# Two transformer layers on one core: shared expert around the routed slots, narrow softmax steps, and head norms in four lane groups

## The edit

The head norms' sums lie on four groups of 32 partitions, one per 128 tokens, so square root and reciprocal work on 128 partitions by 128, and the matmuls into and out of them are four with 128 columns for each one of 512. Tiles 2 and 3 are no longer stored and reloaded: the shared expert runs tile 3 first, from SBUF, with the sort between its products, then tiles 0 and 1 (reloaded during layer 0), and tile 2 after the routed slots. Rows of tiles 2 and 3 are scattered from SBUF, and the last four experts' weights are loaded once tile 3 is done and stored. In narrow attention steps VectorE subtracts the maxima into SBUF, and ScalarE takes one exponential over all eight heads.

```diff
+        SHARED = (3, 0, 1, 2)
+        pooled_of = [A.chunk(8, 2), over("w_proj"), A.pooled, streams[1].pooled]
+        x1_of = [A.chunk(17, 2), over("w_g"), A.x, streams[1].x]
+        x2_of = [A.chunk(17, 2), over("w_g"), A.chunk(17, 2), streams[1].x]
+        rows_of = [A.rows(15), A.rows(13), A.pooled_rows, streams[1].pooled_rows]
...
@@ SyncE, after the first pair
-            pair_out(PAIRS - 1, False)
...
-            shared_in(0)
-            shared_in(1)
+            for u in (0, 1):
+                sp.wait_ge(pe_proj.sem, pe_proj.at(PAIRS - 1, 1, u))
+            for tile in (0, 1):
+                fetch(x1_of[tile], x1_dram, tile, ffn_in[tile])
+                fetch(rows_of[tile], rows_dram, tile, rows_got[tile])
...
-            for e in range(5, EXPERTS):
-                sp.dma_start(expert_w[:, e, :], dram["expert_w"][e]).then_inc(late_expert_in.sem, 16)
...
+            for j in (0, 1, 2):
+                tile = SHARED[j]
+                sp.wait_ge(x2_ready.sem, x2_ready.at(j, 1))
+                keep(x2_dram, tile, x2_of[tile], x2_stored[tile % 2])
+                if j == 0:
+                    sp.wait_ge(x2_stored[1].sem, x2_stored[1].at(1, 0))
+                    sp.wait_ge(last_scattered.sem, 2 * NS * 16)
+                    sp.wait_ge(sort_dve.sem, ORDER_STEPS)
+                    for e in range(5, EXPERTS):
+                        sp.dma_start(expert_w[:, e, :], dram["expert_w"][e]).then_inc(late_expert_in.sem, 16)
...
@@ GpSimd, scatter
-            for t in range(TILES):
-                pool.wait_ge(rows_got[t % 2].sem, rows_got[t % 2].at(t // 2, 16))
+            for t in (3, 0, 1, 2):
+                if t < 2:
+                    pool.wait_ge(rows_got[t].sem, rows_got[t].at(0, 16))
+                else:
+                    pool.wait_ge(pool_rows_ready.sem, pool_rows_ready.at(PAIRS - 1, 1, t % 2))
...
@@ ScalarE
-                    step(t, a(s.rms_b, s.bank(3, p=HEADS_B), ACT.Sqrt, bias=col("zero", 0, HEADS_B)), rms_sqrt)
+                    step(t, a(s.rms_b, s.bank(3)[:, 0:P], ACT.Sqrt, bias=col("zero")), rms_sqrt)
...
                 for u, s in enumerate(streams):
+                    act.wait_ge(pe_pool_rows.sem, pe_pool_rows.at(t, 1, u))
+                    step(t, a(s.pooled_rows, s.token_banks(2), ACT.Copy), pool_rows_ready)
+                for u, s in enumerate(streams):
                     act.wait_ge(top_ready.sem, top_ready.at(t, 1, u))
                     step(t, a(s.sm(160, NS), s.sm(160, NS), ACT.Exp), route_exp)
...
@@ ScalarE, probs_out
+                    if g.width == P:
+                        step(t, a(s.both_probs, s.both_probs, ACT.Exp), probs_ready)
+                        return
...
@@ VectorE, scan_attention
-                    step(t, v.tensor_tensor(s.yg, s.yg, s.bank(0, 4), ALU.mult), ynorm_ready)
+                    by_block = s.yg.rearrange("p c (k n) -> p c k n", k=NS)
+                    step(t, v.tensor_tensor(by_block, by_block, s.bank(0, 4).rearrange("p k (c n) -> p c k n", c=IC), ALU.mult),
+                         ynorm_ready)
...
@@ VectorE, attention
+                def less_maxima(m, u, s):
+                    g = step_of(m)
+                    if g.width == P:
+                        if m:
+                            dve.wait_ge(pe_probs_t[1].sem, pe_probs_t[1].at(t, m, u))
+                        top = s.sm(320 + g.at, 2 * g.per)[:, :, None].broadcast_to([P, 2 * g.per, P])
+                        step(t, v.tensor_tensor(s.both_probs.rearrange("p (n k) -> p n k", k=P),
+                                                s.bank(0, 2).rearrange("p a (j k) -> p (a j) k", j=g.per), top, ALU.subtract),
+                             row_max)
...
                         if m + 1 < NM:
                             maxima(m + 1, u, s)
                         even_probs_t_out(m, u, s)
+                        if m + 1 < NM:
+                            less_maxima(m + 1, u, s)
...
@@ VectorE, order of the stages
-            order()
-            with dve.Fori(0, PAIRS) as t:
-                shared_expert(t)
+            order(True)
+            shared_gates(0, (0, 1))
+            order(False)
+            shared_gates(0, range(2, FC))
+            shared_sum(0)
+            for j in (1, 2):
+                shared_gates(j, range(FC))
+                shared_sum(j)
...
             slot_gate(SLOT_PAIRS - 1, 1)
+            shared_gates(3, range(FC))
+            shared_sum(3)
...
@@ TensorE, scan_attention
-                        for k, part in enumerate((s.cos_t, s.sin_t)):
-                            ins = mm(s.bank(3, p=HEADS_B), w["head_sum"][:, c, :], part, start=False,
-                                     stop=c == IC - 1 and k == 1, skip_group_check=True)
+                        for part in (s.cos_t, s.sin_t):
+                            for k in range(NS):
+                                ins = mm(s.bank(3)[32 * k:32 * k + 32, 0:P], w["head_sum"][:, c, :], part[:, k * P:(k + 1) * P],
+                                         start=False, stop=c == IC - 1 and part is s.sin_t, skip_group_check=True)
...
                     for c in range(IC):
-                        ins = head_rows(s, c, c, s.rms_b)
+                        for k in range(NS):
+                            lanes = slice(32 * k, 32 * k + 32)
+                            ins = mm(s.bank(k)[:, c * P:(c + 1) * P], w["head_sel"][lanes, c, :], s.rms_b[lanes, :],
+                                     start=True, stop=True, skip_group_check=True)
...
@@ TensorE, order of the stages
-            order()
             pe.wait_ge(expert_in.sem, 5 * 16)
-            with pe.Fori(0, PAIRS) as t:
-                shared_expert(t)
+            for u in (0, 1):
+                pe.wait_ge(pool_rows_ready.sem, pool_rows_ready.at(PAIRS - 1, 1, u))
+                pe.wait_ge(top_ready.sem, top_ready.at(PAIRS - 1, 1, u))
+            shared_up(0, (0, 1))
+            order()
+            shared_up(0, range(2, FC))
+            shared_down(0)
+            for j in (1, 2):
+                shared_up(j, range(FC))
+                shared_down(j)
             pe.wait_ge(late_expert_in.sem, (EXPERTS - 5) * 16)
...
             slot_down(SLOT_PAIRS - 1, 1)
+            shared_up(3, range(FC))
+            shared_down(3)
```

More of the change, by code:

```diff
@@ L247, in __init__ @@
                 self.cat_b = own[:, 3586:3586 + BT * DC].rearrange("p (b c) -> p b c", b=BT)
-                self.x2 = part(4096, 1024, "p (c n) -> p c n", c=DC)
-                picks_at = [6 * 1024 + k * 6 * 1024 for k in (0, 1)] if u else [13 * 1024, 14 * 1024]
-                self.picked = [spare[:, at:at + 1024].rearrange("p (s d) -> p s d", s=NS) for at in picks_at]
+                self.x2 = part(3592, 1024, "p (c n) -> p c n", c=DC)
+                flat_in = w["w_in"][:, :, :].rearrange("p c n -> p (c n)")
+                picks, first = (flat_in, 0) if u else (spare, EXPERT + 2 * OWN)
+                self.picked = [picks[:, at:at + 1024].rearrange("p (s d) -> p s d", s=NS) for at in (first, first + 1024)]
             def sm(self, at, n, p=P):
@@ L280, in adaln_attention_ffn, with over @@
         blend_ends = spare[0:ND, 16 * T:16 * T + D]
[L282 to L295, removed]
+        zeros = spare[:, 5 * EXPERT + UNITS * T:][:, 0:D]
+        earlier = spare[:, 5 * EXPERT + UNITS * T + D:][:, 0:P]
+        slot_block = spare[0:1, 5 * EXPERT + UNITS * T + D + P:][:, 0:SLOTS * (NE - 1)].rearrange("p (j e) -> p j e", j=SLOTS)
+        def over(name):
+            return w[name][:, :, :].rearrange("p a n -> p (a n)").rearrange("p (c n) -> p c n", c=DC)
+        SHARED = (3, 0, 1, 2)
[3 more added lines that the diff above has]
+        rows_of = [A.rows(15), A.rows(13), A.pooled_rows, streams[1].pooled_rows]
+        g_buf, act_h = A.chunk(2, 4), [A.unit(6), A.unit(7)]
+        slot_rows = A.unit(19).rearrange("p (q d) -> p q d", q=2)
+        slot_t = A.unit(10).rearrange("p (q c n) -> p q c n", q=2, c=DC)
+        slot_out = A.unit(8).rearrange("p (q d) -> p q d", q=2)
+        slot_h, slot_g = [A.unit(13), A.unit(14)], [A.unit(15), A.unit(16)]
+        slot_g_t = [A.chunk(11, 4, 1), A.chunk(12, 4, 1)]
         x1_dram = nc.dram_tensor("x1_scratch", (TILES, P, DC, T), F32).ap()
@@ L408, in adaln_attention_ffn @@
         rows_got = [signal(f"rows_got_{u}", 16) for u in (0, 1)]
-        x2_stored = [further(x1_stored[u], PAIRS, 16) for u in (0, 1)]
+        x2_stored = [further(x1_stored[u], PAIRS - 1, 16) for u in (0, 1)]
+        last_scattered = signal("last_scattered", 0)
         scattered = [signal(f"scattered_{u}", 2 * NS * 16) for u in (0, 1)]
[L411 to L416, removed]
+        pe_up = signal("pe_up", FC)
+        h_tanh = signal("h_tanh", FC)
+        h_read = signal("h_read", FC)
+        g_ready = signal("g_ready", FC)
+        pe_down = signal("pe_down", 1)
+        x2_ready = signal("x2_ready", 1, before=1)
         slot_rows_in = [signal(f"slot_rows_in_{p}", 16) for p in (0, 1)]
```

(116 more changed lines are left out.)

95 lines of the change are left out of this document (38 added, 57 removed).

## The computation

```python
# layer 0, attention: norms per head (32 heads of 16), over running sums
mean_sq = (sum(square(re), -1) + sum(square(im), -1)) / (2 * SD)
rs = rsqrt(mean_sq[..., None] + 1e-05)
y = dot(re * rs * norm_scale[:SD], W_re) + dot(im * rs * norm_scale[SD:], W_im)
x = x + (y * x_gate) @ out_proj_w
# layer 0, FFN: on pooled rows; top 2 of 8 routed experts, and a shared expert
def swiglu(x, w1, w2, w3):
    h = x @ w1
    return h * sigmoid(h) * (x @ w2) @ w3
out = vmap(one_expert)(ew1, ew2, ew3, w).sum(0) + swiglu(pooled, sw1, sw2, sw3)
x = x + out
# layer 1, attention: 16 heads of 16, causal
att = where(causal, q @ k.T / sqrt(head_dim), -inf)
y = softmax(att, axis=-1) @ v
```

## The kernel as it stood

| What | Profile |
|---|---|
| TensorE busy, matmul | 1061.1 us, 76% |
| VectorE busy | 786.9 us, 56% |
| ScalarE busy | 504.8 us, 36% |
| Chain that ended last | TensorE 57%, VectorE 22%, issue 9%, ScalarE 9% |
| Granted clock, 490 to 515 us (end of head norms, pair 1) | 0.64 |
| Granted clock, 575 to 587 us (sorting, reload) | 0.56 |
| Granted clock, 909 to 947 us (end of slots, gather) | 0.69 |
| Granted clock, 684 to 909 us (slots) | 1.00 |
| One tile of shared expert in the chain, 629.27 to 649.87 us | 13.73 + 6.87 us |
| VectorE maximum over 128x1024 (L1584) | 1.22 us |
| VectorE multiply after the head norms (L1289) | 2.29 us |

### Profiler output for the unedited kernel

One profiled execution on the slowest core, in us unless ns is written; L12 is line 12 of the kernel. 1 busy time (PEld: TensorE's weight loads), 2 busy tenths in 40 slices (PEclk: granted clock), 3 DMA queues, 4 the chain that ended last, 5 costly groups with the idle time before them and its releaser, 6 DMA issues.

```text
span 1393.1 us, 16045 instructions
## 1 busy us (share of the span) xinstructions
PE 1061.1 (76%) x4974; PEld 611.9 (44%) x4975; DVE 786.9 (56%) x1486; ACT 504.8 (36%) x916; POOL 69.1 (5%) x77
## 2 busy tenths in 40 slices
PE   4987868699868686799799999935469845258955
PEld 1762222367623233544366666623246523135632
DVE  4866996646469945333222222215956574785566
ACT  2215781331158713111122222212158811227861
POOL 0000000000000000052000000044000000000000
PEclk9997896899879867799999999977689975679986
DMA  6000000150500000573111111154200001000000
GB/s 222 1 0 1 0 0 0 60 181 32 227 1 0 0 0 31 192 279 119 41 44 44 45 45 45 41 181 121 57 1 2 2 1 61 1 0 1 2 1 30
DMA packets 39045, 73.70 MB, mean 53 GB/s; under 512 B 7673, under 2 KB 28194, under 8 KB 37442
## 3 DMA queue, kind: packets, MB, share of 16 engines
q1 hardware_dynamic: 29426, 51.37, 10.7%
q0 software_dynamic: 3792, 16.26, 3.2%
q10 hardware_dynamic: 5760, 5.25, 1.1%
HBM read 47.68 MB, written 25.17 MB: 52 GB/s over the span
## 4 chain that ended last, share of the span: by engine, by line
PE 57%; DVE 22%; issue 9%; ACT 9%; DMA 1%; SPq 1%; POOL 0%; DVEq 0%; ACTq 0%; POOLq 0%
PE psum L1686 36%; PE psum L1739 4%; PE psum L2037 2%; PE psum L2025 2%; PE psum L1776 2%; ACT expert_w L922 2%; DVE expert_w L1188 2%; DVE arena L1188 2%; PE psum L1905 2%; ACT arena L922 2%; PE psum L1928 1%; SPq L523 1%; PE psum L2055 1%; DVE arena L1274 1%; PE psum L2018 1%
## 5 line engine op out<-in xcount | busy, mean ns | idle before, releaser
L1686 PE MATMUL psum<-expert_w,arena 128*128 x640 | 222.8, 491 | 3.8 <-DVE arena L1467 2.3
L1686 PEld LDWEIGHTS psum<-expert_w,arena 128*128 128x128 f32 x640 | 116.4, 192 | 53.9 <-issue 45.7
L1458 DVE SCALAR_TENSOR_TENSOR arena<-arena,psum 128x512 f32<-128x512 f32 x40 | 27.5, 687 | 132.4 <-ACT arena L867 132.4
L1981 PE MATMUL psum<-ident_b,arena 128*128 128x128 bf16 x64 | 8.2, 309 | 98.7 <-DVE arena L992 76.4
L1686 PE MATMUL psum<-arena,expert_w 128*128 128x512 f32 (+1 forms) x176 | 72.9, 575 | 11.6 <-DMA arena<-x_scratch 4.5
L922 ACT ACTIVATE arena<-psum,small_a 128x128 f32<-128x128 f32 (+1 forms) x128 | 53.8, 421 | 16.1 <-DVE small_a L1584 9.0
L877 ACT ACTIVATE arena<-psum 128x256 f32<-128x256 f32 x40 | 15.3, 383 | 121.6 <-PE psum L1686 121.6
L1686 PEld LDWEIGHTS psum<-arena,expert_w 128*128 128x128 f32 x176 | 36.1, 208 | 47.0 <-issue 40.3
L922 ACT ACTIVATE expert_w<-psum,small_b 128x128 f32<-128x128 f32 (+1 forms) x128 | 53.8, 421 | 7.3 <-ACT expert_w L930 3.6
L1686 PE MATMUL psum<-arena,w_in 128*128 128x512 f32 (+1 forms) x72 | 43.4, 741 | 13.6 <-DVE arena L1262 13.6
L1981 PEld LDWEIGHTS psum<-ident_b,arena 128*128 128x128 bf16 x64 | 6.2, 140 | 101.9 <-DVE arena L992 77.7
(11 more groups left out here) (533 smaller groups left out, 2187.3 us busy)
## 6 DMA issues: line engine op xcount, KB each, us to landing
expert_w<-in_expert_w POOLq DMA_DIRECT2D x5, 1536.0 KB, 13.3
expert_w<-in_expert_w SPq DMA_DIRECT2D x4, 1536.0 KB, 18.4
slot_in_scratch<-expert_w SPq DMA_DIRECT2D x1, 5120.0 KB, 17.3
arena<-slot_in_scratch SPq DMA_DIRECT2D x40, 128.0 KB, 2.0
slot_out_scratch<-arena ACTq DMA_DIRECT2D x40, 128.0 KB, 1.7
x_scratch<-arena SPq DMA_DIRECT2D x6, 512.0 KB, 2.6
arena<-pooled_scratch SPq DMA_DIRECT2D x4, 512.0 KB, 3.7
arena<-x_scratch SPq DMA_DIRECT2D x4, 512.0 KB, 5.4
```

The costliest lines, as they stand in the source:

```text
L1686: ins = mm(dst, lhs, rhs, start=k == 0, stop=k == len(pairs) - 1)
```

## Expected

Three stretches with different limits, TensorE waiting or doing work that shrinks in each: head norms 20 us, shared expert about 25 us, attention about 10 us, 55 us in sum. Predicted 1342 us, between 1322 and 1362.

## On the chip

Run time went down by 3.7%.

The kernel after takes 1345.55 us (median of four runs, 1344.91 to 1345.87), against 1397.18 us (1395.91 to 1397.83) before: 51.6 us less, a ratio of 0.9631 with a 95% interval of 0.9614 to 0.9648. The profiled execution took 1344.91 us; its span is 1343.0 us, 50.1 us shorter than before.

A forecast was written before the change was run, and what follows sets the result against it.

The forecast's parts named there:

- Head norms, forecast 20 us: Head norms of both pairs: shorter reciprocal and spread through four lane groups, counted as 10 us for each of two pairs.
- the spread: Head norms: spreading the reciprocals to all channels keeps TensorE busy 14.02 us before, expected near 5 us.
- the projection behind it: After the head norms: the projection will run longer at the lower clock, since less work precedes it; no separate size.
- Shared expert, forecast 25 us: Shared expert: starting tile 3 from SBUF and moving tile 2 behind the slots save together about 25 us.
- The start without a reload: Shared expert's start: tile 3 begins at once from SBUF instead of after a store and reload, saving about 8 us.
- hole of 4 us for the sort: Shared expert's start with tile 3: a hole of some 4 us remains where VectorE sorts.
- the gather's wait of 21.8 us: Behind the slots: tile 2 (20.6 us) moves into this hole; VectorE then adds about 4 us before the first transposes.
- the last four experts' weights: Routed slots: the late expert weights should land before the slots need them.
- Attention, forecast 10 us: Narrow attention steps: one exponential of about 1.1 us replaces eight of 367 ns, saving about 10 us.
- sixteen half steps: Narrow attention steps: sixteen half steps give 0.5 to 0.6 us each, about 10 us.
- the head norms' own terms: Head norms: reciprocal 3.35 to near 0.9 us, spread 14.02 to near 5 us, VectorE's 2.29 us multiply no longer hidden.
- the other side's case: Small matmuls don't overlap (20 us lost), late weights hold up slots, the rest comes to nothing: 1,412 us; slower given 0.04.

## Afterwards

### Why the prediction was right, and where its steps missed

The time was forecast as 1342 us, between 1322 and 1362, and is 1345.55 us. The main cause of the gain of 51.6 us is two things of nearly equal size. The head norms in four lane groups alone made the kernel 24.1 us faster, and the shared expert's new order alone 20.5 us. The narrow attention steps alone gave 5.3 us. The parts add up: 49.9 us apart, 51.6 us together.

**Head norms, forecast 20 us: 24.1 us, by another split.** The forecast put the spread (the matmuls that bring the reciprocals to the channels) near 5 us a pair and expected the projection behind it to run longer at the lower clock. In pair 1 both were wrong. The 32 products of a stream take 1.22 us, because the four lane groups run at the same time: with all of them on one group, 64 products took 11.7 us instead of 2.2 us and the kernel 1358.75 us, though at a lower clock (0.61, against 1.00). And the projection of pair 1 got faster, 14.00 us after 16.42 us. Before, TensorE stood still before the spread and ran at 0.50 of its clock, the level of 1.2 GHz, through it; after, the spread and the projection of pair 1 ran at 1.00, 2.4 GHz. The term was mis-sized because the forecast expected the lower clock to stay, where about half of the old 14.02 us was the clock. Another 1.5 us, gained between the products `y` and the reciprocal (3.93 us before, 2.38 after), were no term of it. In pair 0 the forecast of a slower projection did hold (16.27 us after 15.41 us): VectorE prepares masks for 3.7 us ahead of the multiply there, and TensorE idles for 5 us. So pair 1 gained 16.5 us from its products `y` to the end of the projection and pair 0 only 9.0 us, where 10 us each were forecast.

The Trainium skill's page "TensorE: Matmul & The Clock Gate", section "Measured speedup vs the span model", gives a measured speedup of 3.07 times for four row groups of 32 rows with 512 columns. Here 11.7 to 2.2 us is 5.3 times, of which the clock has a part (1.00 against 0.61 granted): corrected by that it is 3.2 times, an estimate that comes near to the page's figure.

**Shared expert, forecast 25 us: 20.5 us, after a loss that the forecast didn't have.** The start without a reload was worth 11.9 us where 8 were forecast: the lead over the kernel before rose from 20.3 us at the end of the prompt work to 32.2 us at the end of the first tile. No hole of 4 us for the sort came up: TensorE went from tile 3's products up to its products down without a stop, and the hole behind the prompt work fell from 11.61 to 1.37 us. That the gather's wait of 21.8 us would take in tile 2 at a price of about 4 us was right (26.0 us with the tile inside), and the last four experts' weights, issued at 582.4 us and needed at 624, held up nothing. But two steps were missing. First, the order of two ScalarE steps at the end of a pair, part of the same change, was not priced: the routing's exponential now waits behind two copies that need later products, VectorE waits 7.25 us for it, and TensorE stands 2.81 us at the pair boundary and goes on at a clock of 0.92, where it is 1.00 with the old order. With the old order put back the kernel took 1339.39 us, so this cost 6.2 us. Second, the first adapter (layer 1's first products, behind the gather) ran at half clock from 889 to 903 us, and stream 1 there lost 4.1 us. The pause of 5.4 us ahead of it does not explain that: with tile 2 put ahead of the slots the pause was 22.6 us, and the way from the first transposes to stream 1's first products took 19.3 us as well. In all five profiles with the shared expert's new order it took 19.3 to 19.4 us, in the three with the old one 15.3 to 16.7 us. What keeps the clock down longer stays open.

Put ahead of the slots, tile 2 made the kernel only 9.5 us slower (1355.03 us). Its own 20.6 us, less the 4 us by which it was forecast to lengthen the way behind the slots, would be 16.6. Behind the slots it lengthens that way by 3.4 us (26.0 against 22.6), and ahead of them it hides 3.3 us of the load of the first slot rows, so that 13.9 us are left; the rest is not explained.

The Trainium skill's page "Perfetto Trace Analysis", section "Per-engine timelines", says that ScalarE and VectorE take their instructions strictly in order. The trace agrees: the routing's exponentials had their inputs by 281.45 us, and the first ran at 288.45 us, right behind the second copy.

**Attention, forecast 10 us: 5.3 us.** The sizes of the single instructions were right: one exponential of 1.06 us, and a half step (one stream's part of a narrow step) of 3.33 us on VectorE against 3.96 us on ScalarE. Where the quotients of the step before fall due, VectorE needs 4.08 us, but there ScalarE had needed 4.59 us, so these half steps gain as well. The forecast's own terms, sixteen half steps at 0.5 to 0.6 us, give 8 to 9.6 us and not 10. In the kernel after, the attention of pair 0 got 3.5 us shorter and that of pair 1 5.1 us. Most of that came in each pair's second batch of narrow steps: 19.94 us instead of 22.67, from its first maximum to the third one of the wide steps behind it. Pair 0's first batch gained only 0.4 us (21.55 instead of 21.96): TensorE began it at half clock, with 4.8 us for a half step, and was granted 0.67 there (983 to 998 us), where the kernel before had 0.84 (1029 to 1044 us). With the narrow steps alone it was granted 0.83 there, and the same batch gained 2.2 us. A lower clock in these steps was no term of the forecast. With the narrow steps alone the profiled execution showed 4.9 us per pair, but the median of ten runs only 5.3 us in all (3.8 to 7.1). That difference is not explained beyond the lower mean clock of the slower runs (0.854 to 0.859 against 0.863).

The Trainium skill's page "ScalarE: Activation LUTs", section "What ACT_TABLE_LOAD costs", gives 280 ns plus 0.833 ns per element for an instruction whose bias is a pointer operand, and 186 ns plus the same with immediates. By that, as an estimate, 128 elements with such a bias are 387 ns and 1,024 without one 1,039 ns; the trace has 367 and 1,058 ns.

The forecast sum of 55 us came near to the measured 51.6 us partly by errors that cancel: the norms gave 4 us more, the attention 5 us less and the shared expert 4.5 us less. Two sums in the forecast do not come out: the head norms' own terms give at most 9.2 us a pair and not 10, and the other side's case, 20 us lost on small matmuls and nothing gained elsewhere, is 1,417 us and not 1,412. That case took 300 ns for each small matmul, one after the other; even with all on one lane group 64 of them took 11.7 us, 183 ns each.

### What to carry to other kernels

A matmul whose rows fill only 32 lanes can be worth splitting over the four lane groups even with the same columns in all, as it was here; before pricing it, look at the granted clock of the old rows, since part of a long row may be the clock (here half of 14.0 us). Work that is moved into a wait is worth less than its length where the old place also hid something (here 3.3 us of a load). A step put earlier in an engine's queue holds up all behind it: check for each reordered pair which of the two has its input first, here 7 us apart.

### What the runs showed of the hardware that was not expected

Back-to-back products need not run at the full clock (2.4 GHz) at once. After a pause of 3.8 us the old spread ran for 14 us without a gap at a granted clock of 0.50 (1.2 GHz), and the first adapter of the kernel after, busy for 12.4 of 14.0 us, at 0.50 as well; the new spread, after a pause of 2.4 us, ran at 1.00. The length of the pause does not order them: the first adapter left the half clock some 7 us after it began in the kernel before, behind a pause of 21.8 us, and some 15 us after it began in the kernel after, behind 5.4 us, and just as late with tile 2 ahead of the slots, behind 22.6 us. In one lane group, 64 products of 128 columns took 11.7 us and the 16 products of 512 columns before 14.0 us. At their clocks of 0.61 and 0.50 that is about 7.1 and 7.0 us of full clock, an estimate: smaller products alone gained nothing in TensorE's work here, the groups side by side gained it all.
